# First two units' parts stored by token halves, and the shift row's copy behind the next exponentials

## What was changed

The parts of units 0 and 1 are stored in two steps: the first 256 tokens where the whole unit was stored before, the other 256 from SyncE's queue after the placement of half 0 and ahead of the load of half 2, with semaphores of their own; a load waits for its half alone. The ScalarE copy of the shift row is an event of its own ("row"); in the loop it and the placement behind it are held until after the exponentials of the next chunk. Matmuls that keep TensorE's clock up are 14 and 6 in place of 6 around the first five maxima of half 1.

```diff
--- before.py
+++ after.py
@@ -222,9 +222,9 @@
 
     ev = [("awake", 12), ("xt", 0), ("proj", 1, "k"), ("proj", 1, "q"), ("take", 1, "k"), ("proj", 0, "k"), ("take", 1, "q")]
     ev += [("proj", 0, "q"), ("take", 0, "k"), ("take", 0, "q"), ("diagonal", 0), ("proj", 0, "v"), ("take", 0, "v"), ("load", 1)]
-    ev += [("std", p) for p in range(1, UNITS)] + [("awake", 6)] + maxima(0) + [("proj", 1, "v"), ("minus", 0), ("shift", 0)]
-    ev += [("load", 0), ("place", 0), ("take", 1, "v"), ("diagonal", 2), ("load", 2), ("normalise", 1), ("awake", 6)]
-    ev += maxima(1)[:5]
+    ev += [("std", p) for p in range(1, UNITS)] + [("awake", 6)] + maxima(0) + [("proj", 1, "v"), ("minus", 0), ("shift", 0), ("row", 0)]
+    ev += [("load", 0), ("place", 0), ("take", 1, "v"), ("diagonal", 2), ("store", 1), ("store", 0), ("load", 2)]
+    ev += [("normalise", 1), ("awake", 14)] + maxima(1)[:5] + [("awake", 6)]
     held = []
     for v in range(HALVES):
         spread = maxima(v + 2) if v + 2 < HALVES else []
@@ -251,12 +251,12 @@
                         ev.append(("take",) + e[1:])
             ev.append(("pv", v, c))
             for e in extra:
-                if e[0] == "evac" and v + 1 < HALVES:
-                    held.append(e)
+                if e[0] in ("evac", "place") and v + 1 < HALVES:
+                    held += [("row", e[1])] * (e[0] == "place") + [e]
                 elif e[0] != "proj":
                     ev.append(e)
         if v == 0:
-            ev += [("minus", 1), ("xt", 1), ("shift", 1), ("place", 1)] + maxima(2)
+            ev += [("minus", 1), ("xt", 1), ("shift", 1), ("row", 1), ("place", 1)] + maxima(2)
             for part in "kqv":
                 ev += [("proj", 2, part), ("take", 2, part)]
             ev.append(("minus", 2))
@@ -366,7 +366,8 @@
         k_copied, q_copied = sem("k_copied"), sem("q_copied")
         diagonal_first, diagonal_later = sem("diagonal_first"), sem("diagonal_later")
         hi_ready, lo_ready = sem("hi_ready"), sem("lo_ready")
-        parts_stored, first_stored = sem("parts_stored"), sem("first_stored")
+        parts_stored = sem("parts_stored")
+        half_stored, rest_stored = ([sem(f"{name}_stored{i}") for i in range(2)] for name in ("half", "rest"))
         qk_loaded = [sem(f"qk_loaded{i}") for i in range(4)]
         v_ready = sem("v_ready")
         ml_ready = sem("ml_ready")
@@ -427,20 +428,22 @@
             first = (o_raw[:, 0, :], o_raw[:, 1, :]) if k == "k" else (o_val[:, :], o_rec[:, :])
             return tuple(t.bitcast(F32R) for t in first)
 
-        def parts_done(u):
-
-            return (first_stored, 96) if u == 0 else (parts_stored, 96 * u)
-
-        def store_parts(eng, u, k, stored):
+        def parts_done(u, b=1):
+
+            if u < 2:
+                return (half_stored[u], 96) if b == 0 else (rest_stored[u], 96)
+            return parts_stored, 96 * (u - 1)
+
+        def store_parts(eng, u, k, cols, stored):
             n = "kq".index(k)
-            high, low = (t.bitcast(F32) for t in parts_of(u, k))
+            high, low = (t[:, cols].bitcast(F32) for t in parts_of(u, k))
             scratch = dram["parts"][u % 2][n].rearrange("(h r) t -> h r t", r=32)
             eng.wait_ge(hi_ready, place_of[u, k])
             for r in ((0, 2), (0, 1))[n]:
-                eng.dma_start(scratch[:, 8 * r:8 * r + 8, :], high).then_inc(stored, 16)
+                eng.dma_start(scratch[:, 8 * r:8 * r + 8, cols], high).then_inc(stored, 16)
             eng.wait_ge(lo_ready, place_of[u, k])
             r = (1, 2)[n]
-            eng.dma_start(scratch[:, 8 * r:8 * r + 8, :], low).then_inc(stored, 16)
+            eng.dma_start(scratch[:, 8 * r:8 * r + 8, cols], low).then_inc(stored, 16)
 
         @block.sync
         def _(sp):
@@ -467,12 +470,18 @@
                     if u >= 2 and k == "k":
                         for b in range(2):
                             sp.wait_ge(qk_loaded[2 * b + u % 2], 80 * (u // 2))
-                    store_parts(sp, u, k, parts_stored)
+                    if u == 1:
+                        store_parts(sp, u, k, slice(0, HT), half_stored[u])
+                    else:
+                        store_parts(sp, u, k, slice(0, UT), parts_stored)
+                elif e[0] == "store":
+                    for k in "kq":
+                        store_parts(sp, e[1], k, slice(HT, UT), rest_stored[e[1]])
                 elif e[0] == "load":
                     v = e[1]
                     u, b = unit_of(v), v // 2 % 2
                     cols = slice(HT * b, HT * (b + 1))
-                    sp.wait_ge(*parts_done(u))
+                    sp.wait_ge(*parts_done(u, b))
                     if v < 4:
                         sp.wait_ge(aux_set, 128)
                         for done in ((zeroed_g, zeroed_g_too) if u else (zeroed, zeroed_too)):
@@ -737,7 +746,7 @@
                                          ).then_inc(hi_ready, 1)
                     if (u, k) == (0, "q"):
                         for part in "kq":
-                            store_parts(act, 0, part, first_stored)
+                            store_parts(act, 0, part, slice(0, HT), half_stored[0])
                 elif e[0] == "take":
                     u = e[1]
                     bank = in_bank(act, ("proj", u, "v"))
@@ -755,9 +764,9 @@
                     for n, k in enumerate("gl"):
                         bank = in_bank(act, ("w", k))
                         nc.scalar.copy(w_out[k][:, :], bank[:, 0:E]).then_inc(w_ready, 1)
-                elif e[0] == "shift":
+                elif e[0] == "row":
                     v = e[1]
-                    bank = in_bank(act, e)
+                    bank = in_bank(act, ("shift", v))
                     if v >= 1:
                         act.wait_ge(mrow_placed, 64 * v)
                     nc.scalar.copy(mrow[:, :], bank[0:32, 0:HT]).then_inc(mrow_ready, 1)
```

## What the kernel has to compute

```python
def _mha(x, w_in, b_in, w_out, b_out, num_heads):        # 16 heads of 8
    q, k, v = jnp.split(x @ w_in.T + b_in, 3, axis=-1)
    ...
    scores = jnp.einsum('...qhd,...khd->...hqk', q * dh ** (-0.5), k)
    probs = jax.nn.softmax(scores, axis=-1)
    out = jnp.einsum('...hqk,...khd->...qhd', probs, v).reshape(lead + (L, E))
    return out @ w_out.T + b_out
...
g = _mha(x, w_in_g, ...)                                 # x: 8 x 256 x 128
l = _mha(x.reshape(8, 16, 16, 128), w_in_l, ...).reshape(8, 256, 128)
return jnp.concatenate([g, l], axis=-1) @ w_f.T + b_f
```

## The kernel as it stood

| | |
|---|---|
| median of 3 runs | 484.86 us (483.91 to 486.58) |
| profiled execution, its span | 489.43 us, 487.5 us |
| TensorE matmul busy | 413.8 us (85%) |
| VectorE busy | 282.0 us (58%) |
| ScalarE busy | 247.9 us (51%) |
| GpSimd busy | 109.6 us (22%) |
| mean granted TensorE clock | 0.93 |
| DMA moved | 46.67 MB |

### One profiled run, no edit

One profiled execution on the slowest core, in us unless ns is written; L12 is line 12 of the kernel. 1 busy time (PEld: TensorE's weight loads), 2 busy tenths in 40 slices (PEclk: granted clock), 3 DMA queues, 4 the chain that ended last, 5 costly groups with the idle time before them and its releaser, 6 DMA issues. The chain is left out here.

```text
span 487.5 us, 9109 instructions
## 1 busy us (share of the span) xinstructions
PE 413.8 (85%) x3360; PEld 238.9 (49%) x3360; DVE 282.0 (58%) x699; ACT 247.9 (51%) x496; POOL 109.6 (22%) x150
## 2 busy tenths in 40 slices
PE   6748798989999999996999889819999999878991
PEld 5546555555565655654444523215555556553331
DVE  7736656456637474744606546595464576761856
ACT  6314354747556565653577546675413422215664
POOL 7370503915060424210101000002632122200000
PEclk9868889999999999999799979966999999989995
DMA  6898454366955777556111300000000000012002
GB/s 210 260 221 170 149 161 129 103 146 200 237 159 118 220 177 236 143 128 239 51 62 34 86 3 0 1 0 1 0 1 1 1 0 2 2 34 54 0 1 87
DMA packets 36315, 46.67 MB, mean 96 GB/s; under 512 B 4784, under 2 KB 25648, under 8 KB 35696
## 3 DMA queue, kind: packets, MB, share of 16 engines
q1 hardware_dynamic: 35408, 44.52, 34.3%
q10 hardware_dynamic: 864, 1.57, 1.1%
HBM read 25.93 MB, written 18.58 MB: 91 GB/s over the span
## 5 line engine op out<-in xcount | busy, mean ns | idle before, releaser
L771 ACT ACTIVATE a_probs<-a_st 128x512 f32<-128x512 f32 x192 | 102.6, 598 | 53.8 <-PE a_st L820 28.9
L666 DVE TENSOR_REDUCE a_mx<-a_work 128x2 f32<-128x512 f32 x128 | 82.5, 687 | 41.0 <-PE a_work L906 40.6
L906 PE MATMUL a_work<-a_kst,a_qbd 128*128 128x256 f32 x256 | 58.7, 323 | 5.8 <-DMA a_qbd<-scratch_parts 4.7
L587 POOL TENSOR_SCALAR w_rest<-const,a_own_head 128x256 f32<-128x256 f32 x56 | 50.8, 928 | 50.8 <-DVE const L648 29.1
L906 PEld LDWEIGHTS a_work<-a_kst,a_qbd 128*128 128x128 f32 x256 | 45.0, 204 | 30.4 <-issue 13.7
L820 PE MATMUL a_st<-a_qbd,a_kst 128*128 128x512 f32 x128 | 52.9, 432 | 5.3 <-ACT a_probs L771 5.3
L840 PE MATMUL a_pv<-a_probs,a_vx 128*32 128x256 f32 x512 | 42.2, 402 | 0.4 <-ACT a_probs L771 0.4
L597 POOL TENSOR_TENSOR a_o_nrm<-a_o_val,a_o_rec 128x512 f32<-128x512 f32 x7 | 8.9, 1276 | 118.2 <-issue 49.1
L824 PE MATMUL a_st<-a_qbd,a_kst 128*128 128x512 f32 x64 | 27.9, 477 | 8.6 <-ACT a_probs L771 5.4
L1518 DVE TENSOR_TENSOR r_masked<-r_s,const 128x1024 f32<-128x1024 f32 x16 | 19.4, 1214 | 17.8 <-PE r_s L1659 17.8
L820 PEld LDWEIGHTS a_st<-a_qbd,a_kst 128*128 128x128 f32 x128 | 24.1, 196 | 11.4 <-ACT a_probs L771 8.6
(11 more groups left out here) (203 smaller groups left out, 746.3 us busy)
## 6 DMA issues: line engine op xcount, KB each, us to landing
a_kst<-scratch_parts SPq DMA_DIRECT2D x16, 512.0 KB, 5.1
a_qbd<-scratch_parts SPq DMA_DIRECT2D x32, 128.0 KB, 4.9
a_qbd<-scratch_parts SPq DMA_DIRECT2D x32, 120.0 KB, 6.0
scratch_parts<-a_khi SPq DMA_DIRECT2D x14, 256.0 KB
scratch_parts<-a_qhi SPq DMA_DIRECT2D x14, 256.0 KB
scratch_o<-a_o_raw SPq DMA_DIRECT2D x7, 512.0 KB, 3.8
f_xp<-ln_xt SPq DMA_DIRECT2D x4, 512.0 KB, 5.4
scratch_parts<-a_klo SPq DMA_DIRECT2D x7, 256.0 KB
```

Of the source, the lines that this page charges most:

```text
L587: ins = nc.gpsimd.tensor_scalar(kbd[:, h, :], k_all[:, at:at + HT], own_head[:, h:h + 1], None, ALU.mult)
L666: nc.vector.tensor_reduce(mx[:, AJ * qt + j:AJ * qt + j + 2, g], bank[:, :].rearrange("p (h k) -> p h k", h=2), AX_X, ALU.max).then_inc(ma ...
L771: nc.scalar.activation(probs[n % 4][:, 512 * half:512 * (half + 1)], st[m % 3][:, :], ACT.Exp, scale=A_SCALE).then_inc(probs_ready, 1)
L906: ins = pe.matmul(bank[:, HT * i:HT * (i + 1)], q[:, g, j + i, at:at + P], k[:, g, HT * b:HT * (b + 1)], start=True, stop=True)
```

## Measured

Change in run time: -1.1%.

The changed kernel takes 481.68 us (median of 11 runs, 477.45 to 483.82) beside 485.5 us for the kernel before (11 runs); the ratio is 0.9893, with an interval of 0.9861 to 0.9925. Measured again, beside the kernel before and one other, it came to 480.1 us and a ratio of 0.9913 (0.9877 to 0.9950). The profiled execution took 483.82 us, the slowest of its runs, its span 481.9 us; that of before took 489.43 us (span 487.5 us), above all 11 of its runs (483.54 to 489.3), so the two spans overstate the gain.

What follows compares the result with a forecast made beforehand. It took the DMA engines to bound the head, and in the loop ScalarE's row copy, waiting for TensorE, to hold up exponentials. Sum: 484.86 - 0.5 (head) - 3 (loop) = 481.4 us, range 477 to 486.5.

Steps and rivals of the forecast that it cites:

- Half 0's earlier start: Head: storing one token half of units 0 and 1 first lets half 0 start 3 to 5 us earlier.
- The lead given back to the loads behind: Head: loads of halves 2 and 3 wait for second stores; half 3's lands near 51 to 53 us, delaying half 1.
- The head's term, 0 to 1 us: Head, up to about 55 us: the early gain is given back, leaving 0 to 1 us; 0.5 in the sum.
- The loop's term, 3 us: Steady attention loop: moving ScalarE's row copy, which holds up ready exponentials, recovers 3 of some 6 us.
- The way to slower, half 1's rows held until 57 us: Head: second stores and two loads hold half 1's rows; 4 us net of 1 us loop gain, 488 us; slower 0.15.
- the 14 us for the smaller stores: Head: 3 MB of stores in 1 KB rows at the load's rate take about 14 us in place of 10.

Runs made afterwards that it cites:

- the split alone: The changed kernel with the shift row's copy back right behind the shift; stores by halves and added clock-keeping matmuls stay: 482.11 us against 485.46 us, ratio 0.9945.

## Review

### Why the forecast of 481.4 us held and its two terms did not

The time was met (forecast 481.4 us, measured 481.68 us and 480.1 us), but by luck: the two terms of the sum were mis-sized in opposite directions. The head, the work before the steady loop over the 16 halves of 256 tokens, was put at 0.5 us and measured 3.4 us by the medians with the stores alone; the moved copy in the loop was put at 3 us and brought nothing by itself.

**The main cause is the stores by token halves.** With the copy of the shift row put back where it was (and the added clock-keeping matmuls left in), the kernel took 482.11 us against 485.46 us (ratio 0.9945, 0.9919 to 0.9970); with the copy moved alone it took 486.79 us (ratio 1.0018, 0.9987 to 1.0048), no gain that shows. By the ratios the stores bring 0.55% of the 0.87 to 1.07% of the whole change; where the rest comes from is open (below).

**Half 0's earlier start: right, and near in its size.** It was forecast 3 to 5 us earlier. It went from 37.29 to 32.07 us, and to 31.14 us in a second profile. With the copy moved alone, which leaves this stretch as it was before, half 0 started at 35.01 us, so the gain is 2.9 to 6.2 us, depending on the pair of profiles.

**The lead given back to the loads behind: right as a mechanism, and near in its size.** The load of half 3 was expected at 51 to 53 us and half 1's start at 52 to 53 us; the scores of half 1 started at 51.41 us, after a wait of 5.14 us. With the placement of half 1's rows issued ahead of that load they started at 46.33 us, but the first maximum that needs the load then waited 4.29 us until 51.38 us, and half 2 started only 0.7 us earlier. So the place in the queue set when half 1 started, but half 2 hung on that load, which was there at about 51 us in either order. The Trainium skill, DMA: Bandwidth & Descriptors, Queues, rings and completion order, says that each DMA engine takes descriptors in ring order; the trace agrees for the small placement, which was of use at 51.41 us behind the loads and at 46.33 us ahead of them.

**The head's term, 0 to 1 us: this step failed.** It stopped at half 1's start. There the lead is 1.4 us (1.8 us with the split alone), but beside the kernel with the copy moved alone, whose half 1 starts at 51.08 us, it is nothing (0.1 us with the split alone): up to that point 0 to 1 us was a fair figure. But while TensorE waits for the DMA, VectorE finishes the copies of the next 512 tokens (unit 2) and so comes sooner to their normalised tokens; for both TensorE waited within half 1 before: the last of the copies ends at about 47.7 us with the split alone, 3.3 us before half 1 starts, and at about 54.7 us before, 1.9 us after half 1's start. These lines, TensorE's waits from 50 to 78 us of the kernel before, are gone with the split, and stand unchanged (2.2 and 0.7 us) where the copy is moved alone:

```profile
PE a_work L156 <- DVE ln_xn L142: 2.2, 1, 2.2
PE a_work L906 <- DVE const L654: 0.7, 1, 0.7
```

They come to 2.9 us, and half 1 lasts 22.40 us with the split alone in place of 25.37 us, 3.0 us less. A granted clock of 0.50 occurs in half 1 of both kernels (59 to 62 us before, 50 to 53 us with the split alone), so the clock is no ready explanation of the 3.0 us. By half 2 the head is thus worth 0.1 to 1.8 us and these 3.0 us, 3.1 to 4.8 us with the split alone; with the whole change half 2 starts 3.3 us earlier than before. By the runs the split is worth 3.4 us in the medians (2.7 us by the ratio).

**The loop's term, 3 us: this step failed too.** The waits it was to remove did go: those of the scores on exponentials fell from 10.4 to 4.8 us between 70 and 250 us. But the placement is issued behind the later copy, and waits for placed rows rose from 0.8 to 5.5 us. Halves 4 and 8 do gain: half 4 lasts 10.99 us in place of 11.96. Halves 1 and 2 lose as much: there ScalarE's copy of the normalised tokens stands between as well. In half 1 the row's copy holds one of the three work banks longer, and TensorE waits 1.4 us for it; at the end of half 2 TensorE waits 0.93 us for rows that are placed late. With the early copy left in halves 1 and 2 alone, half 2 lasted 10.43 us in place of 11.63 and both waits were gone (478.66 us for the kernel, against 480.1 us for the whole change beside it, a difference that the intervals do not prove). Over halves 1 to 12 the moved copy shows no gain: 164.72 us without it, 164.79 us with it. The copy can hold up what is behind it because ScalarE takes its work in order, as the Trainium skill, Perfetto Trace Analysis, Tensor Engine Instruction, has it (strict FIFO); the trace agrees: with the whole change the transpose of the row within half 1 ended at 55.89 us, but its copy ran at 58.34 us, behind the copy of the normalised tokens at 56.88 us and two exponentials at 57.37 us.

**The way to slower, half 1's rows held until 57 us: did not come.** In none of the profiles with stores by halves did half 1 start after 51.41 us.

The added clock-keeping matmuls show no part in the gain: with their number as before the kernel took 479.94 us (ratio 0.9900, 0.9865 to 0.9935) and half 1 started at 50.05 us.

Open: the two parts alone would multiply to 0.9945 x 1.0018 = 0.9963, and the whole came to 0.9893 and 0.9913. Some runs speak for a gain of the moved copy on top of the split: beside the same runs of the kernel before, the whole change with the clock-keeping matmuls as before took 479.26 to 480.89 us in 4 runs and the split alone, with the added matmuls, 480.59 to 485.12 us in 12, 2.2 us between the medians; the intervals of the two ratios overlap. Up to half 13 the starts of the halves show no such gain. But from the start of half 15 to the end of the span the profiles of the kernel before and of the split alone took 237.7 and 237.8 us, and the six with the moved copy 234.1 to 235.9 us. With the split alone the granted clock was 0.75 and 0.82 in the two stretches of 8 us from 277 us on, in the second of the kernel's stages; in the second profile of the whole change it was 1.00 in both. One profile of each kernel does not show whether the moved copy brings this about, so whether the parts help each other was not settled.

### What to carry to other kernels

Where the DMA engines are full, storing first what the first consumer needs brings that consumer forward but saves no byte: look for the load that is last in the same stretch, as it sets what remains of the lead. Count also what other engines finish during the new wait. Before a copy is moved behind other work, find who waits for its result and for the buffer that it empties: here a later placement and a bank that was held longer took back, over the halves that were compared, all that the exponentials gained.

### What the runs showed of the hardware that was not expected

From about 37 us before and from 40 us with the change the DMA engines moved nearly the same, the loads of halves 2 and 3 and the weights between them. Before, three stretches of 3 us from 37 us on ran at 191, 258 and 187 GB/s, at DMA shares of 1.17, 1.01 and 1.01; with the change, two such stretches from 40 us on ran at 294 and 308 GB/s, at shares of 1.03 and 1.06. So the byte rate of the DMA engines while they were full was not a fixed number even for nearly the same transfers, and the 14 us for the smaller stores, worked out at 211 GB/s, had no firm ground. What slows the first was not tried.
